# Sixteen-head attention in row halves: the two maxima jobs of a step moved from behind its second score to behind its third

### What does this kernel compute?

```python
def _L0_xattn_ref(values, keys, query, Wv, Wk, Wq, Wo, bo):
    v = (values @ Wv.T).reshape(N, -1, H, Dh)
    k = (keys @ Wk.T).reshape(N, -1, H, Dh)
    q = (query @ Wq.T).reshape(N, -1, H, Dh)
    energy = jnp.einsum('nqhd,nkhd->nhqk', q, k)
    attn = jax.nn.softmax(energy / jnp.sqrt(jnp.float32(EMBED_DIM)), axis=3)
    out = jnp.einsum('nhql,nlhd->nqhd', attn, v).reshape(N, -1, H * Dh)
    return out @ Wo.T + bo
...
x = x + jnp.tanh(g_xattn[0]) * _L0_xattn_ref(ctx_1024, ctx_1024, _layernorm(x, axis=-1), ...)
x = x + jnp.tanh(g_ffn[0]) * _L0_ffn_ref(_layernorm(x, axis=-1), ...)
x = x + jnp.tanh(g_xattn[1]) * _L1_xattn_ref(_layernorm(x, axis=-1), ctx_1024, ctx_1024, ...)
x = x + jnp.tanh(g_ffn[1]) * _L1_ffn_ref(_layernorm(x, axis=-1), ...)
```

### What was edited?

The two maxima jobs of each step are issued when the third score has been issued rather than the second. The order of a step becomes: scores 0, 1 and 2, the two maxima jobs, score 3, the four values. Nothing else changes; every wait keeps its count.

```diff
--- before.py
+++ after.py
@@ -337,7 +337,7 @@
     NLOAD = 2 * 2 * len(Q_PART)
     INVERT_IN, INVERT_AT = 3, (14, 16, 18)
     TURN_AT = 10
-    BETWEEN = 2
+    BETWEEN = 3
     NJ = len(max_jobs)
     PER_STEP = NJ // KT
     assert NJ == PER_STEP * KT and QT * REST <= MSPAN
```

### Where does the old version spend its time?

One profiled execution on the slowest core, in us unless ns is written; L12 is line 12 of the kernel. 1 busy time (PEld: TensorE's weight loads), 2 busy tenths in 40 slices (PEclk: granted clock), 3 DMA queues, 4 the chain that ended last, 5 costly groups with the idle time before them and its releaser, 6 DMA issues. The chain is left out here.

```text
span 3468.5 us, 60381 instructions
## 1 busy us (share of the span) xinstructions
PE 3307.5 (95%) x21500; PEld 2115.7 (61%) x21500; DVE 2446.8 (71%) x5435; ACT 1545.6 (45%) x2800; POOL 440.0 (13%) x478
## 2 busy tenths in 40 slices
PE   9988999999999999769979999969999999999999
PEld 5654333333333333358864445448889898888988
DVE  3347888888888888150016565568888888888886
ACT  3324877777788777412214343322222222222221
POOL 0022111111111100030003342300000000000000
PEclk9987999999999999679989999989999999999999
DMA  8784455454545441142111232130000000000000
GB/s 311 284 263 65 79 90 85 84 90 81 89 85 89 73 66 25 35 170 93 36 57 52 69 102 73 44 130 10 11 12 11 12 9 12 11 11 12 11 12 8
DMA packets 118247, 247.90 MB, mean 71 GB/s; under 512 B 17448, under 2 KB 71568, under 8 KB 117584
## 3 DMA queue, kind: packets, MB, share of 16 engines
q1 hardware_dynamic: 102896, 209.48, 25.7%
q0 software_dynamic: 10288, 31.21, 2.7%
q10 hardware_dynamic: 4912, 5.27, 0.5%
HBM read 153.07 MB, written 92.29 MB: 71 GB/s over the span
## 5 line engine op out<-in xcount | busy, mean ns | idle before, releaser
L698 DVE TENSOR_REDUCE at_pmax<-at_psm 128x2 f32<-128x1024 f32 (+1 forms) x832 | 941.7, 1179 | 153.0 <-PE at_psm L528 148.1
L635 ACT ACTIVATE ring<-at_pss 128x512 f32<-128x512 f32 (+1 forms) x1664 | 879.7, 599 | 244.8 <-PE at_pss L552 239.7
L552 PE MATMUL at_pss<-at_qs,at_ks 50*128 50x512 f32 (+1 forms) x1664 | 525.8, 480 | 20.0 <-ACT ring L635 8.4
L552 PEld LDWEIGHTS at_pss<-at_qs,at_ks 50*128 50x128 f32 (+1 forms) x1664 | 230.2, 185 | 495.2 <-ACT ring L635 437.3
L1864 PE MATMUL mt_psd<-mt_xl,mt_key_in 128*128 128x128 f32 x4096 | 490.2, 278 | 2.6 <-DMA mt_key_out<-m_out 2.6
L1864 PEld LDWEIGHTS mt_psd<-mt_xl,mt_key_in 128*128 128x128 f32 x4096 | 468.8, 193 | 4.0 <-DMA mt_key_out<-m_out 2.8
L560 PE MATMUL at_pso<-ring,at_vw 128*32 128x512 f32 (+1 forms) x3328 | 461.9, 628 | 0.0
L1890 PE MATMUL mt_psu<-mt_key_out,mt_g 128*128 128x256 f32 x2048 | 447.4, 379 | 1.3 <-DVE mt_g L2102 1.3
L1890 PEld LDWEIGHTS mt_psu<-mt_key_out,mt_g 128*128 128x128 f32 x2048 | 386.8, 190 | 52.5 <-DVE mt_g L2102 1.4
L528 PE MATMUL at_psm<-at_ks,at_qs 48*128 48x512 f32 (+1 forms) x2048 | 352.0, 404 | 25.3 <-DVE at_pmax L698 18.8
L1952 ACT ACTIVATE mt_g<-mt_psd 128x512 f32<-128x512 f32 x256 | 152.7, 597 | 350.8 <-PE mt_psd L1864 350.5
(11 more groups left out here) (232 smaller groups left out, 3816.9 us busy)
## 6 DMA issues: line engine op xcount, KB each, us to landing
at_ks<-k_dram SPq DMA_DIRECT2D x189, 200.1 KB, 7.0
k_dram<-pj_kp SPq DMA_DIRECT2D x16, 1601.0 KB, 8.3
xs_dram<-at_qf POOLq DMA_DIRECT2D x68, 256.0 KB, 2.9
v_dram<-pj_v SPq DMA_DIRECT2D x8, 1664.0 KB, 6.7
at_vd<-v_dram SPq DMA_DIRECT2D x32, 416.0 KB, 10.3
wide_ctxT<-ctxT SPq DMA_DIRECT2D x8, 1601.0 KB, 7.2
at_qs<-q_dram SPq DMA_DIRECT2D x189, 64.0 KB, 7.3
pj_ctx<-ctxT SPq DMA_DIRECT2D x7, 1601.0 KB, 10.9
```

Source lines behind the costliest of these rows:

```text
L552: nc.tensor.matmul(ps_s[0:r, score_slot(u, n), :], ks[rows, g, j // 2, kt * P:kt * P + r], qs[rows, g, j // 2, :], start=True, stop=True). ...
L635: nc.scalar.activation(pr[0:r, (NST * g + n) % PRING, :], ps_s[0:r, score_slot(u, n), :], ACT.Exp, scale=SCALE).then_inc(expd, 1)
L698: nc.vector.tensor_reduce(heads, found, AX.X, ALU.max).then_inc(m_red, 1)
```

### How fast was the old version?

| | before |
|---|---|
| median of 3 runs | 3466.58 us (3465.72 to 3470.15) |
| profiled execution, own time | 3470.18 us |
| its span | 3468.5 us |
| granted TensorE clock, mean | 0.961 |
| PE busy over the span | 3307.5 us (95%) |
| DVE, ACT busy over the span | 2446.8 us (71%), 1545.6 us (45%) |
| 700 to 1000 us: PE, DVE, ACT busy of 300 us | 291.03, 261.56, 237.44 us |
| scores (L552) | 1664 matmuls, mean 480 ns |
| exponentials (L635) | 1664, mean 599 ns |
| maxima on VectorE (L698) | 832, mean 1179 ns |

### What did the forecast say?

The attention loop of 2.67 us a step was taken as bound by TensorE (97% busy) and latency; slots summed to 2.69 to 2.86 us, likeliest 0.06 more times 416 steps, 25 us: 3491 us, 3450 to 3560 in 8 of 10 cases.

### What happened to the run time?

About level: a run takes 0.46% more time than it did.

The changed kernel took 3483.40 us (median; 3477.52 to 3483.73) against 3465.72 us for the kernel before beside it: ratio over the runs 1.0046, 95% interval 1.0031 to 1.0061, 10.7 to 21.1 us slower.

A forecast was written before the change was run, and what follows sets the result against it.

The forecast's parts named there:

- the loop of first score, first exponential, fourth score, values: Attention step: a latency loop of 1.2 + 0.47 + 0.99 us makes 2.66; the change keeps it, little to win.
- The fourth score's wait for ScalarE: Fourth score in the step before: its weights waited 0.42 us for ScalarE; the change was to remove such stalls.
- four TensorE slots become five: TensorE in each attention step: scores 2 and 3 run alone, adding a slot; likeliest 0.06 us more a step.
- a slot: TensorE time from the first scores to the maxima, put at 0.35 us; 0.30 to 0.35 for score 2.
- The hole between the two maxima jobs: Between a step's maxima jobs on TensorE: 0.86 us against two slots of 0.35, so 0.16 us removed.
- 25 us slower, 3491 us: Whole kernel: 0.06 us more a step times 416 steps gives 25 us, so 3491 us; chance of slower 0.63.
- If a lone score costs clearly less than a pair: Other side, attention step: score 3 runs straight into the values, step about 2.59 us, time 3435 us; faster 0.22.

### Why the prediction came out on the right side, and where its reason failed

The main cause of the measured outcome is one step in thirteen. The attention loop runs in units of 13 steps (0 to 12), and in step 10 of each TensorE turns (transposes) the maxima for the next unit. In that step the third score waits for the first exponential of its own step, and starts 1.24 us after the first score. The maxima used to run inside that wait; behind the third score they run after it. That step grew from 2.81 to 3.24 us and the next from 2.68 to 2.87. With that step alone put back, the changed kernel took 3470.5 us instead of 3483.4; with that step alone changed, the kernel before took 3481.9 us instead of 3467.1.

Point by point:

- *The change keeps the loop of first score, first exponential, fourth score, values, so that there is little to win.* Held. Over steps 2 to 8 of units 6 to 29 without a drop of the clock (163 before, 164 after) the fourth score starts 1.245 us after the first before and 1.246 after (medians), and the values 0.42 us behind it in both. The period stayed at 2.665 us. The fourth score's wait for ScalarE, which was to be removed, stayed too: 0.30 us in an ordinary step after.
- *The third and the fourth score lose their partners, four TensorE slots become five, 0.06 us more in each of 416 steps.* This step failed: beside steps 5, 7, 10 and 11 no step grew by more than 0.005 us. The third score kept a partner: a maxima matmul of the other half starts beside it in all 164 steps. And a slot was priced too high, at 0.30 to 0.35 us: the next matmul on the third score's own half starts 0.23 us behind it. Even with a slot of its own for the third score, the fourth would by an estimate from these starts have room 1.05 us after the first (0.34 for the first pair, 0.23 for the third score, 0.24 for each maxima job), and the exponential that it needs lets it start at 1.245 us only. Putting the halves of the maxima jobs in the order that pairs them in the program left the time at 3480.5 us.
- *The hole between the two maxima jobs (of two matmuls each, one on either row half), 0.16 us, is removed.* Misread. The step from which it was taken was step 5 of a unit, whose second job waits for a maximum that a transpose of 0.70 us on VectorE had made late; beside step 11, behind the turn, only steps 5 to 7 have such a hole, in or behind the steps in which VectorE does the pieces of the softmax division. In steps 0 to 4 and 8 before, the second job starts 0.23 to 0.24 us behind the first. Nor was it removed: in step 5 the second job came 0.53 us behind the first before (702.18 to 702.71) and 0.75 us after (707.83 to 708.58).
- *25 us slower, 3491 us.* The measured loss was 17.7 us (10.7 to 21.1), 3483.4 us. The near size is chance: 416 steps times 0.06 us stood in for 30 turns times 0.61 us, 18 us (behind the turn of unit 30 no maxima are left to find, and its step 10 kept its 2.81 us). What the prediction missed is in the source: the waits of the step of the turn count one exponential further, and no row of that step was read.
- *If a lone score costs clearly less than a pair, 3435 us.* A slot is shorter than was assumed, 0.23 us, yet nothing was won, as the loop of latency bounds the step.

A small part lies elsewhere. VectorE's first maximum starts 1.01 us after the first score in steps 0 to 3 and 8, where it was 0.77 to 0.78, because the upper row half of the array now does the third score ahead of its first maxima matmul. Behind a transpose of the division on VectorE, in steps 4 and 6, that slack was needed: the transpose of step 4 and step 5 after the change,

```profile
705.43 0.70 DVE L678 STREAM_TRANSPOSE quad<-quad 128x512 f32<-128x512 f32 x1
...
706.17 2.36 DVE L698 TENSOR_REDUCE at_pmax<-at_psm 128x2 f32<-128x1024 f32 x2
...
707.49 0.73 PE L552 MATMUL at_pss<-at_qs,at_ks 50*128 50x512 f32 x3
...
707.83 1.25 PE L528 MATMUL at_psm<-at_ks,at_qs 48*128 48x512 f32 x4
...
708.58 0.19 PEld L528 LDWEIGHTS at_psm<-at_ks,at_qs 48*128 48x128 f32 x2 [0.57 <-DVE at_pmax L698]
...
709.25 1.07 PE L560 MATMUL at_pso<-ring,at_vw 128*32 128x512 f32 x8
```

Step 5 has its second maxima job 1.09 us after the first score, behind the maxima of step 4, and the values at 1.76 us, where ordinary steps have them at 1.67; steps 5 and 7 grew by 0.08 us each. With the turn step put back this is what remains: 0.17 us a unit, 5 us in 31, against a measured 3.4 us (1.4 to 8.7).

One thing stays open. 30 units at 0.79 us make 24 us, and at most 21.1 us were measured. In the two profiles the clock fell differently. Two stretches of a unit's length in the kernel before (columns: us, then busy us of PE, PEld, DVE, ACT, POOL with counts, granted clock, DMA share, GB/s):

```profile
582.20:617.00 34.80, 33.97 (x223) 12.79 (x221) 30.92 (x30) 27.96 (x54) 5.03 (x7) 1.00 0.53 87
652.00:689.00 37.00, 35.19 (x225) 13.61 (x224) 30.92 (x30) 28.05 (x55) 5.03 (x7) 0.95 0.50 82
```

The same work takes 2.2 us longer where the granted clock is 0.95. Units touched by such drops were 9 of 31 before and 5 of 31 after, and between the starts of the first and the last unit the profiles differ by 16.1 us rather than 24. Outside these units the profiled execution of the changed kernel was 8.7 us shorter, with a granted clock of 0.79 instead of 0.66 in the first 106 us from the start of the last unit, so that the two profiled spans differ by 7.4 us only. The mean granted clocks of the single runs lean the same way: 0.963 to 0.965 in the five runs of the changed kernel, 0.959 to 0.964 with a median of 0.961 in 24 runs of the kernel before. The widest gap, 23 us by the units against 13.4 measured with the halves of the maxima jobs swapped, goes with the highest clock, 0.963 to 0.967. So fewer drops may make up the gap; why the clock dropped less is not shown.

### What carries over to other kernels?

Where a loop has a special step, price a reordering in that step first: an order that is nearly free in twelve steps can move work behind a wait that only the thirteenth has. Measure the period of every step of the loop before taking one excerpt for all; here the excerpt that was read was itself an odd step. Work that fills a wait should stand ahead of the instruction that waits, since TensorE did not take the maxima past a waiting score in the turn step: the score started at 1012.75, the first of them at 1012.86.

### What did the hardware show unexpectedly?

Scores and maxima use 50 and 48 of the 64 rows of one half of the array, and matmuls on the two halves ran as two streams. Step 6 of a unit of the changed kernel (timeline) shows it most plainly:

```profile
710.58 0.40 PE L528 MATMUL at_psm<-at_ks,at_qs 48*128 48x512 f32 x1
710.59 0.40 PE L552 MATMUL at_pss<-at_qs,at_ks 50*128 50x512 f32 x1
710.83 0.81 PE L528 MATMUL at_psm<-at_ks,at_qs 48*128 48x512 f32 x3
```

The third score is on the upper half, the first maxima matmul in the program too, the second on the lower. At 710.58 one maxima matmul starts 0.01 us ahead of the score, and the next 0.25 us later. The one that starts early is the job's second, as the record with the job's semaphore shows: in 164 of 164 steps it starts within 0.02 us of the third score, and the job's first 0.23 us after it. With the halves swapped it is the job's first, in 167 of 167. So a matmul on a free half started ahead of an earlier one whose half was taken, and the third score did not run alone. The end was still signalled in program order: the job's semaphore, which its second matmul raises, rose 0.25 us after that matmul's modelled end and 0.02 us after that of the first (medians of 164 steps; 0.02 us after either in the kernel before). VectorE started only then (703.16 in the step of 702.15, against modelled ends of 702.88 and 703.12).

The Trainium skill says of this, in "TensorEngine Tiling (Array Packing)", Key Properties, that different tiles can load weights and multiply in parallel; the trace agrees (710.58 and 710.59). In "TensorE: Matmul & The Clock Gate", The mechanism, the Trainium skill says that matmuls start and end strictly in program order; the starts in this trace differ, the signalled ends agree. The unchanged period of 2.665 us doesn't decide between the two, since the fourth score waits for its exponential until 1.245 us either way.

Busy time misled as well. The page's line for the maxima matmuls, before and then after:

```profile
L528 PE MATMUL at_psm<-at_ks,at_qs 48*128 48x512 f32 (+1 forms) x2048 | 352.0, 404 | 25.3 <-DVE at_pmax L698 18.8
```

```profile
L528 PE MATMUL at_psm<-at_ks,at_qs 48*128 48x512 f32 (+1 forms) x2048 | 421.2, 404 | 19.2 <-DVE at_pmax L698 10.7
```

69 us more of busy time, at the same 404 ns for one, are only the halves running staggered instead of together: the ordinary step did not lengthen by it.
